# Retention block: keys turned once, and the two halves of the score work assigned to query heads 0-7 and 8-15

## The diff under test

`kr` holds each key head once, `kT` has four tiles of 128 columns instead of eight. Slot 2j + r of `kr` holds key head 4r + j, and slot 2j + r of `qr` holds query head 8r + j, so that after the transposes the lower half of the partitions holds query heads 0-7 with key heads 0-3 and the upper half query heads 8-15 with key heads 4-7. The rotary turn is written by two instructions for the queries (8 heads each) and one for the keys; the transposes and their copies go in three groups instead of four. The weights take four instructions of four heads each, since two neighbouring query heads share a decay and an instruction reads every decay once.

```diff
@@ -888,12 +888,12 @@
         qkr = m.sb("qkr", [P, ROT, RD])
         qks = m.sb("qks", [P, ROT, RD])
         qr = m.sb("qr", [P, QH, RD])
-        kr = m.sb("kr", [P, KVH, 2, RD])
+        kr = m.sb("kr", [P, KVH, RD])
         vx = m.sb("vx", [P, NB, KVH, RD + 1])
         gate = m.sb("gate", [P, 6, KVH])
         cut = m.sb("cut", [P, KVH, P])
         decay = m.sb("decay", [P, KVH, P])
-        qT, kT = m.sb("qT", [P, KVH, P]), m.sb("kT", [P, KVH, P])
+        qT, kT = m.sb("qT", [P, KVH, P]), m.sb("kT", [P, KVH // 2, P])
         s_abs, u = m.sb("s_abs", [P, QH, P]), m.sb("u", [P, QH, P])
         um, ru = m.sb("um", [P, QH]), m.sb("ru", [P, QH])
         aT = m.sb("aT", [P, QH, P])
@@ -959,7 +959,7 @@
                             pe.wait_ge(w_in[g], 16)
                         else:
                             if g == 0:
-                                pe.wait_ge(S["qk_copied"], 4 * b)
+                                pe.wait_ge(S["qk_copied"], 3 * b)
                             if g == 1:
                                 pe.wait_ge(S["decay_exp"], 2 * b)
                         if g >= 2:
@@ -973,13 +973,13 @@
 
                     pe.wait_ge(S["proj_read"], (b + 1) * NPJ)
                     after(pe, S["y_copied"], 2 * (b - 1))
-                    for i in range(4):
-                        src = qr if i < 2 else kr
-                        flat = src[:].rearrange("p h d -> p (h d)") if i < 2 else src[:].rearrange("p h r d -> p (h r d)")
-                        if i % 2 == 0:
-                            pe.wait_ge(S["rotated"], 2 * b + i // 2 + 1)
-                        if i >= 2:
-                            pe.wait_ge(S["qk_copied"], 4 * b + i - 1)
+                    for i in range(3):
+                        flat = (qr if i < 2 else kr)[:].rearrange("p h d -> p (h d)")
+                        if i == 0:
+                            pe.wait_ge(S["rotated"], 3 * b + 2)
+                        if i == 2:
+                            pe.wait_ge(S["rotated"], 3 * b + 3)
+                            pe.wait_ge(S["qk_copied"], 3 * b + 1)
                         for j in range(4):
                             at = ((i % 2) * 4 + j) * P
                             last = pe.transpose(ps[4 + i % 2][:, j * P:(j + 1) * P], flat[:, at:at + P], k["ident"][:])
@@ -994,13 +994,13 @@
                                   start=True, stop=True).then_inc(S["decay_made"], 1)
 
                 def scores(b):
-                    pe.wait_ge(S["qk_copied"], 4 * b + 4)
+                    pe.wait_ge(S["qk_copied"], 3 * b + 3)
                     after(pe, S["num_read"], 4 * b)
                     pe.wait_ge(S["xT"], NB)
                     for r in range(2):
                         for h in range(KVH):
                             last = pe.matmul(ps2[r][:, h * P:(h + 1) * P], qT[r * RD:(r + 1) * RD, h, :],
-                                             kT[r * RD:(r + 1) * RD, h, :], start=True, stop=True)
+                                             kT[r * RD:(r + 1) * RD, h // 2, :], start=True, stop=True)
                         last.then_inc(S["scores"], 1)
 
                 def numerators(b):
@@ -1063,7 +1063,7 @@
 
                     act.wait_ge(S["proj"], b * NPJ + g + 1)
                     if g == 0:
-                        after(act, S["rotated"], 2 * b)
+                        after(act, S["rotated"], 3 * b)
                     src = ps[5 + g % 2]
                     if g < 3:
                         ins = nc.scalar.copy(qk[:, g * 8:(g + 1) * 8, :], src[:].rearrange("p (h d) -> p h d", d=RD))
@@ -1081,8 +1081,8 @@
                     nc.scalar.activation(gate[:, 4, :], gate[:, 3, :], ACT.Ln).then_inc(S["l_gate"], 1)
 
                 def keep_qk(b):
-                    for i in range(4):
-                        act.wait_ge(S["qk_turned"], 4 * b + i + 1)
+                    for i in range(3):
+                        act.wait_ge(S["qk_turned"], 3 * b + i + 1)
                         dst = (qT if i < 2 else kT)[:, (i % 2) * 4:(i % 2 + 1) * 4, :].rearrange("p h t -> p (h t)")
                         nc.scalar.copy(dst, ps[4 + i % 2][:]).then_inc(S["qk_copied"], 1)
 
@@ -1095,7 +1095,7 @@
                 def magnitudes(b):
                     for r in range(2):
                         act.wait_ge(S["scores"], 2 * b + r + 1)
-                        nc.scalar.activation(s_abs[:, r:QH:2, :], ps2[r][:].rearrange("p (h s) -> p h s", s=P), ACT.Abs,
+                        nc.scalar.activation(s_abs[:, r * KVH:(r + 1) * KVH, :], ps2[r][:].rearrange("p (h s) -> p h s", s=P), ACT.Abs,
                                              scale=float(RD) ** -0.5).then_inc(S["abs"], 1)
 
                 def squares(b):
@@ -1175,10 +1175,12 @@
                     dve.wait_ge(S["e_gate"], b + 1)
                     nc.vector.tensor_scalar_add(gate[:, 3, :], gate[:, 2, :], 1.0).then_inc(S["gate_1"], 1)
                     s.wait()
-                    after(dve, S["qk_turned"], 4 * b)
-                    nc.vector.tensor_tensor(qr[:], qkr[:, 0:QH], qks[:, 0:QH], ALU.add).then_inc(S["rotated"], 1)
-                    s.mark(nc.vector.tensor_tensor(kr[:, :, 0, :], qkr[:, QH:ROT], qks[:, QH:ROT], ALU.add))
-                    nc.vector.tensor_tensor(kr[:, :, 1, :], qkr[:, QH:ROT], qks[:, QH:ROT], ALU.add).then_inc(S["rotated"], 1)
+                    after(dve, S["qk_turned"], 3 * b)
+                    for r in range(2):
+                        mine = slice(r * KVH, (r + 1) * KVH)
+                        nc.vector.tensor_tensor(qr[:, r:QH:2, :], qkr[:, mine], qks[:, mine], ALU.add).then_inc(S["rotated"], 1)
+                    halves = [tile[:, QH:ROT].rearrange("p (r j) d -> p r j d", r=2) for tile in (qkr, qks)]
+                    nc.vector.tensor_tensor(kr[:].rearrange("p (j r) d -> p r j d", r=2), halves[0], halves[1], ALU.add).then_inc(S["rotated"], 1)
                     s.wait()
                     dve.wait_ge(S["l_gate"], b + 1)
                     s.then(nc.vector.scalar_tensor_tensor(out=gate[:, 5, :], in0=gate[:, 0, :], scalar=0.0, in1=gate[:, 4, :],
@@ -1193,8 +1195,10 @@
                     s.then(nc.vector.tensor_tensor(decay[:], decay[:], causal[:].unsqueeze(1).to_broadcast([P, KVH, P]), ALU.mult))
                     for r in range(2):
                         dve.wait_ge(S["abs"], 2 * b + r + 1)
-                        s.mark(nc.vector.scalar_tensor_tensor(out=u[:, r:QH:2, :], in0=s_abs[:, r:QH:2, :], scalar=1e-30,
-                                                              in1=decay[:], op0=ALU.add, op1=ALU.mult))
+                        for e in range(2):
+                            heads, mine = slice(r * KVH + e, (r + 1) * KVH, 2), slice(r * KVH // 2, (r + 1) * KVH // 2)
+                            s.mark(nc.vector.scalar_tensor_tensor(out=u[:, heads, :], in0=s_abs[:, heads, :], scalar=1e-30,
+                                                                  in1=decay[:, mine, :], op0=ALU.add, op1=ALU.mult))
                     s.wait()
 
                     s.then(nc.vector.tensor_reduce(um[:], u[:], AX.X, ALU.max))
```

## The computation

```python
def _L0_attn_ref(x, w_attn, w_proj, ln_w):      # x: (4, 128, 512), hq = 16, h = 8, d = 64, r = 2, DEG = 2
    qkvg = x @ w_attn
    q = qkvg[..., :hq * d].reshape(B, T, hq, d)
    k = qkvg[..., hq * d:(hq + h) * d].reshape(B, T, h, d)
    v = qkvg[..., (hq + h) * d:QKV].reshape(B, T, h, d)
    log_g = jax.nn.log_sigmoid(6.906768 + qkvg[..., QKV:])
    q = _rope(q)
    k = _rope(k)
    k = jnp.repeat(k, r, axis=2)
    v = jnp.repeat(v, r, axis=2)
    log_G = jnp.repeat(jnp.cumsum(log_g, axis=1), r, axis=2).transpose(0, 2, 1)
    s = jnp.einsum('bthd,bshd->bhts', q, k) * scale
    logits = DEG * jnp.log(jnp.abs(s) + 1e-30) + log_G[:, :, :, None] - log_G[:, :, None, :]
    logits = jnp.where(mask, logits, -jnp.inf)
    m = jax.lax.stop_gradient(jnp.max(logits, axis=-1, keepdims=True))
    a = jnp.where(mask, jnp.exp(logits - m), 0.0)
    num = jnp.einsum('bhts,bshd->bthd', a, v)
    den = jnp.sum(a, axis=-1).transpose(0, 2, 1)
    y = num / (den[..., None] + 1e-06)
    mu = jnp.mean(y, axis=-1, keepdims=True)
    var = jnp.mean((y - mu) ** 2, axis=-1, keepdims=True)
    y = (y - mu) / jnp.sqrt(var + 1e-09) * ln_w
    return y.reshape(B, T, hq * d) @ w_proj
...
x = x + _L0_attn_ref(_layernorm(x, axis=-1), L0_attn_w_attn, L0_attn_w_proj, L0_attn_ln_w)
```

## Where the time went without the edit

| | |
|---|---|
| median of 3 runs | 2299.49 us (2297.78 to 2305.55) |
| profiled execution: time, span | 2300.2 us, 2298.5 us |
| mean granted TensorE clock | 0.962 |
| TensorE busy over the span | 2112.4 us (92%) |
| VectorE busy | 1433.2 us (62%) |
| ScalarE busy | 1359.0 us (59%) |

### One profiled run, no edit

One profiled execution on the slowest core, in us unless ns is written; L12 is line 12 of the kernel. 1 busy time (PEld: TensorE's weight loads), 2 busy tenths in 40 slices (PEclk: granted clock), 3 DMA queues, 4 the chain that ended last, 5 costly groups with the idle time before them and its releaser, 6 DMA issues. The chain is left out here.

```text
span 2298.5 us, 37877 instructions
## 1 busy us (share of the span) xinstructions
PE 2112.4 (92%) x14761; PEld 1635.5 (71%) x14761; DVE 1433.2 (62%) x2424; ACT 1359.0 (59%) x2596; POOL 294.6 (13%) x268
## 2 busy tenths in 40 slices
PE   5999999999978977899999979999999999865798
PEld 3788788788855545688888846887887888654676
DVE  6555455555553864499999955555555554577687
ACT  3566566566643433388888824665665666542675
POOL 1011112121110000100000211111111121102001
PEclk8999999999998987899999999999999999987899
DMA  4001001010004003499999830101010100022897
GB/s 156 20 20 38 19 20 38 20 38 20 20 1 180 1 1 131 196 392 365 364 353 363 306 126 18 38 20 38 20 38 20 38 20 20 1 74 109 330 345 255
DMA packets 54161, 262.35 MB, mean 114 GB/s; under 512 B 9560, under 2 KB 9944, under 8 KB 27616
## 3 DMA queue, kind: packets, MB, share of 16 engines
q1 hardware_dynamic: 47680, 244.71, 28.5%
q0 software_dynamic: 2560, 8.39, 1.1%
q10 hardware_dynamic: 3744, 6.82, 0.8%
HBM read 243.91 MB, written 15.99 MB: 113 GB/s over the span
## 5 line engine op out<-in xcount | busy, mean ns | idle before, releaser
L576 DVE COPY c_pt<-bank 128x512 f32<-128x512 f32 x256 | 177.1, 692 | 553.6 <-PE bank L388 553.5
L779 ACT ACTIVATE c_pr<-wide,c_nmax 128x512 f32<-128x512 f32 x512 | 349.3, 697 | 161.2 <-DVE c_nmax L568 85.4
L257 POOL TENSOR_TENSOR c_clo<-c_raw,c_chi 128x512 fp32r<-128x512 f32 x120 | 153.9, 1285 | 1019.5 <-ACT c_chi L748 1019.5
L388 PE MATMUL bank<-ident,c_pr 128*128 128x128 f32 x2048 | 266.9, 273 | 3.3 <-DVE c_pt L576 2.6
L388 PEld LDWEIGHTS bank<-ident,c_pr 128*128 128x128 f32 x2048 | 239.5, 141 | 37.5 <-DVE c_pt L576 3.5
L762 ACT ACTIVATE c_khi<-bank,c_cols 128x512 fp32r<-128x512 f32 x128 | 88.0, 688 | 244.6 <-PE bank L94 244.6
L1775 DVE TENSOR_TENSOR moe_wlo<-moe_raw,moe_whi 128x2048 fp32r<-128x2048 f32 x97 | 219.3, 2285 | 19.4 <-ACT moe_whi L1638 19.4
L92 PE MATMUL bank<-c_wv_hi,c_chi 128*128 128x512 f32 x512 | 215.6, 421 | 14.4 <-DVE c_clo L507 13.1
L92 PE MATMUL bank<-c_chi,c_wk_hi 128*128 128x512 f32 x512 | 213.7, 417 | 3.3 <-DVE c_klo L554 1.7
L94 PE MATMUL bank<-c_wv_hi,c_clo 128*128 128x512 f32 x512 | 202.8, 396 | 0.0
L94 PE MATMUL bank<-c_chi,c_wk_lo 128*128 128x512 f32 x512 | 201.9, 394 | 0.0
(11 more groups left out here) (383 smaller groups left out, 4060.4 us busy)
## 6 DMA issues: line engine op xcount, KB each, us to landing
moe_hr<-in_L_ffn_w SPq DMA_DIRECT2D x68, 1024.0 KB, 7.1
moe_raw<-in_L_ffn_w SPq DMA_DIRECT2D x52, 1024.0 KB, 7.7
c_raw<-in_ctx SPq DMA_DIRECT2D x30, 1024.0 KB, 4.9
moe_raw<-in_L_ffn_we_gate SPq DMA_DIRECT2D x15, 1024.0 KB, 7.4
moe_raw<-in_L_ffn_we_up SPq DMA_DIRECT2D x15, 1024.0 KB, 6.6
moe_raw<-in_L_ffn_we_down SPq DMA_DIRECT2D x15, 1024.0 KB, 7.2
slot_outputs<-moe_ob ACTq DMA_DIRECT2D x26, 256.0 KB, 7.3
ret_w<-in_L_attn_w_attn SPq DMA_DIRECT2D x4, 1024.0 KB, 9.3
```

The lines of the kernel that those rows point to most:

```text
L257: nc.gpsimd.tensor_tensor(clo[:, g % 2, c, :], raw[:, c, :], f32(chi[:, g % 2, c, :]), ALU.subtract) \
L388: last = pe.transpose(TB[n % 2][:, h * P:(h + 1) * P], pr[:, u % 2, h, n * P:(n + 1) * P], k["ident"][:])
L576: nc.vector.tensor_copy(pt[:, n, :], TB[0][:]).then_inc(pt_dve, 1)
L779: nc.scalar.activation(pr[:, u % 2, h, :], S[h][:], ACT.Exp, bias=nmax[:, b % 2, i, at:at + 1], scale=-1.0 if masked else 1.0, accum_out=d ...
```

## A guess before measuring

TensorE (92% busy) bounds the whole span, but VectorE's chain counts in the changed stage after block 0; -0.8, -0.25, -0.54 and -0.25 us for blocks 0 to 3 sum to -1.8 us, giving 2297.7 us, range 2294 to 2303.

## On the chip

The edit hardly moved the run time (-0.17%).

| | before | after |
|---|---|---|
| median of 22 runs each | 2299.52 us (2294.28 to 2305.55) | 2295.06 us (2291.07 to 2299.47) |
| ratio after to before, 95% interval | | 0.9983 (0.9976 to 0.9991) |
| profiled execution: time, span | 2300.2, 2298.5 us | 2298.72, 2297.0 us |
| mean granted TensorE clock | 0.962 | 0.962 |

A ratio of 0.9983 is 3.9 us (2.1 to 5.5); the two medians themselves lie 4.5 us apart. The groups by line of the kernel after, 700 to 860 us (busy us, mean ns, idle before), answer to the earlier trace rows; L1181 writes the queries, L1183 the keys, L1200 the weights.

What follows compares the result with a forecast made beforehand.

Steps and rivals of the forecast that it cites:

- block 0: Key transposes before the decay sums: half of 1.94 us for eight at the lower clock gone, less 0.14: -0.8 us.
- the weights: On VectorE, four pieces of 512 elements make an estimated 2.74 us against 2.45 for two instructions: 0.29 us more per block.
- VectorE's rotary turn: Per block on VectorE: three pieces of 512 elements make 2.06 us against 2.60, so 0.54 us less.
- the blocks with exposed weights: Blocks 1 and 3: VectorE's chain gains 0.54 us and pays 0.29 for the weights, -0.25 us each.
- TensorE's saved transposes: Four of 0.31 us fewer per block (1.25 us); in blocks 1 to 3 they only lengthen TensorE's waits for VectorE.
- Which blocks pay: Blocks 1 and 3 pay 0.29 us for longer weights; block 2 keeps -0.54 us, as projections after its scores cover them.
- the later queries: On VectorE the queries are complete 0.14 us later, taken off the gain in block 0.

## Looking back

### Why the prediction held in its range and failed on block 0 and the weights

The forecast was 2297.7 us, 1.8 us less than before, in a range of 2294 to 2303; the median came out at 2295.06 us. By the ratio, 0.9983 (0.9976 to 0.9991), that is 3.9 us less. A second set of runs of the same kernel gave 0.9989 (0.9979 to 0.9999), or 2.5 us.

**What the change takes out, and why.** The main cause is VectorE's rotary turn, which got 0.54 us shorter per block because the keys are written once. In block 1 of the kernel before, 2.35 us passed from the start of the queries' sums to the next gate instruction (VectorE's timeline: start us, us, instruction):

```profile
745.69 1.23 DVE L1179 TENSOR_TENSOR ret_qr<-ret_qkr,ret_qks 128x1024 f32<-128x1024 f32 x1
746.84 0.69 DVE L1180 TENSOR_TENSOR ret_kr<-ret_qkr,ret_qks 128x512 f32<-128x512 f32 x1
747.44 0.69 DVE L1181 TENSOR_TENSOR ret_kr<-ret_qkr,ret_qks 128x512 f32<-128x512 f32 x1
748.04 0.16 DVE L1184 SCALAR_TENSOR_TENSOR ret_gate<-ret_gate 128x8 f32<-128x8 f32 x1
```

and 1.81 us in the kernel after:

```profile
743.77 1.29 DVE L1181 TENSOR_TENSOR ret_qr<-ret_qkr,ret_qks 128x512 f32<-128x512 f32 x2
744.98 0.68 DVE L1183 TENSOR_TENSOR ret_kr<-ret_qkr,ret_qks 128x512 f32<-128x512 f32 x1
745.58 0.16 DVE L1186 SCALAR_TENSOR_TENSOR ret_gate<-ret_gate 128x8 f32<-128x8 f32 x1
```

A block is counted here from its first gate addition on VectorE to that of the next block, and block 3 up to its numerators, the transposes of the squared weights. With the second write of the keys put back and nothing else, blocks 1, 2 and 3 grew by 0.62, 0.60 and 0.62 us at once. Less the longer weights, where those are exposed, blocks 1 and 2 and block 3 up to its numerators are 0.41, 0.52 and 0.41 us shorter, and the numbers repeated within 0.01 us in every profile of a kernel with this VectorE work. Block 0 adds 0.36 us of its own or, where the clock stays at full, 0.54 (below). The sum is 1.7 to 1.9 us, 0.07 to 0.08%; the forecast had 1.8. That the two lie so close is partly luck: block 0 was put too high, at 0.8 us, and the blocks with exposed weights too low, at 0.25 us each for 0.41.

**TensorE's saved transposes: the step held in blocks 1 to 3.** The forecast said that four transposes fewer per block would only lengthen waits for VectorE there. With the four put back these blocks kept their lengths to 0.01 us, and the waits in front of the scores and of the decay sums shrank from 0.96 to 0.53 us. So the four take 0.43 us at full clock, not the 1.25 us that the forecast got by adding up four durations of 0.31. An engine that is 92% busy over the kernel, and 95% in the middle of this stage, had room for them all the same.

**The weights: the term was mis-sized.** The forecast added up durations, four of 0.685 us against two of 1.22, and charged 0.29 us. In block 1 the two took 2.36 us together and the four 2.50:

```profile
762.09 2.36 DVE L1196 SCALAR_TENSOR_TENSOR ret_u<-ret_s_abs,ret_decay 128x1024 f32<-128x1024 f32 x2
```

```profile
759.63 2.50 DVE L1200 SCALAR_TENSOR_TENSOR ret_u<-ret_s_abs,ret_decay 128x512 f32<-128x512 f32 x4
```

That is 0.14 us, because the next of these instructions starts some 0.08 us before the end of the one ahead (four in 2.50 us start (2.50 - 0.685) / 3 = 0.605 us apart). So blocks 1 and 3 gained 0.41 us, not 0.25. Which blocks pay was right: block 2 gained 0.52, nearly the whole 0.54, as TensorE's projections cover the longer weights there. By the trace a piece of 512 elements takes 0.685 us and one of 1024 takes 1.224, so every instruction carries an estimated 2 x 0.685 - 1.224 = 0.146 us that does not shrink with its size. The Trainium skill, "VectorE: DVE Perf Modes", section "The TRN2 errata — SBUF-src ops pay a fixed extra latency per instruction", states such a fixed cost per instruction and an add of N float32 elements at (N + 151) / 0.96 ns, which is 691 ns for 512 and by estimate 1224 ns for 1024. The trace agrees within 1%: the adds of the rotary turn took 684 to 688 and 1226 ns.

**Block 0: the step that failed.** The forecast gave it 0.8 us: half of eight key transposes at the lower clock, less 0.14 for the later queries, and it took the low clock as fixed. Neither held. In the first pair of profiles the block was 1.70 us shorter, and most of that was the clock. The changed kernel gave 28.52 us in one profile and 29.79 in another, and 29.40 with the keys written twice on VectorE, which delays nothing in this block; in all three TensorE had been idle for 4.2 us ahead of the transposes. TensorE's timeline shows the first query transposes and the scores of block 0, in the kernel before:

```profile
716.85 1.94 PE L985 MATMUL bank<-ident,ret_qr 128*128 128x128 f32 x8 [4.13 <-DVE ret_qr L1179]
...
723.43 3.50 PE L1002 MATMUL wide<-ret_kT,ret_qT 64*128 64x128 f32 x32
```

and in the kernel after:

```profile
716.70 1.94 PE L985 MATMUL bank<-ident,ret_qr 128*128 128x128 f32 x8 [4.21 <-DVE ret_qr L1181]
...
721.50 3.50 PE L1002 MATMUL wide<-ret_kT,ret_qT 64*128 64x128 f32 x32
```

In the table below, the time at the low clock is that at a granted clock of 0.50 in the profile's windows; half of it is taken off in the last column, as work at 0.50 takes about twice as long (the eight query transposes 1.94 us, and 1.04 in block 1 at 1.0):

| kernel | key transposes | from the first query transpose to the scores, us | of it at the low clock, us | less half of the low part, us |
|---|---|---|---|---|
| before | 8 | 6.58 | 5.95 | 3.60 |
| changed, four transposes put back | 8 | 6.59 | 5.98 | 3.60 |
| changed | 4 | 4.80 | 3.25 | 3.18 |
| changed, keys written twice | 4 | 5.68 | 5.02 | 3.17 |
| changed, once more | 4 | 6.08 | 5.81 | 3.18 |

The last column depends on the number of transposes alone, and from the scores to the next block's gate addition 18.45 us pass in every profile. So the four saved are worth 0.43 us here, as at full clock, and not the 0.97 of half of eight at the lower clock: the low stretch went on past them in all five profiles, and the decay sums behind them moved up into it (3.06 us in the kernel before, 3.41 in the changed kernel's second profile). The queries came 0.07 us later, not 0.14, for the reason given for the weights. That leaves 0.36 us of the 1.70 to the change, and (5.95 - 3.25) / 2 = 1.35 to the shorter low stretch. In the second profile of the changed kernel the low part was almost as long as before (5.81 us for 5.95), and the block was only 0.43 us shorter. What sets the length of the low stretch is not shown; eight key transposes came with 6.8 us of it in all, and four with 6.8 and 3.4. With the clock at full in both kernels the block took 28.00 and 27.46 us, 0.54 less: 0.60 us from the first query transpose to the scores (4.36 against 3.76), less 0.06 for the later queries. What the 0.60 has beyond the 0.43 goes with VectorE, for whose decay rows the weight load of the sums there waited 0.23 us in the kernel before. The Trainium skill, "TensorE: Matmul & The Clock Gate", section "What's actually happening", says that the monitor behind the clock runs free of the kernel, so that the same kernel has differing numbers of cold products from run to run; these profiles agree, with the same products 3.25 and 5.81 us at the low clock.

**What stays open.** The 1.7 to 1.9 us that the blocks show lie inside the interval of the second set of runs (0.2 to 4.8 us) and just below that of the first (2.1 to 5.5 us). A low stretch in block 0 that is shorter more often with the change would add to them on average, but two profiles of the changed kernel cannot show whether it is. Elsewhere executions differ by more than the change is worth: the rest of block 3 took from 18.74 to 22.95 us, by how long the clock stayed low there. With 14 transposes in the idle time ahead of block 0 the kernel before ran at 0.9986 and the changed one at 0.999 and 1.000 of the kernel before, so with them the times show no gain from the change, and no run says why.

### What to carry to other kernels

Ask of every saved instruction which engine ends the wait behind it: here VectorE's 0.54 us per block counted in blocks 1 to 3 and TensorE's transposes only in block 0, although TensorE was the busier. Price a run of short instructions on one engine from start to start, not by their durations: four transposes of 0.31 us were worth 0.43 us, also in the stretch at the lower clock, where the next work took their place. Where a change is worth 0.1%, compare the distances between fixed instructions in several traces, and leave out stretches at the lower clock: those outside it repeated to 0.01 us while whole runs of one kernel spread over 8 us and more.

### What the runs showed of the hardware

Fourteen transposes of a 128 x 128 tile with nothing to wait for took 1.69 us together, though a single one is shown with 0.27 us: they start (1.69 - 0.27) / 13 = 0.11 us apart. Placed in the idle time ahead of block 0, they ended 2.60 to 2.67 us ahead of the next work, so they shortened the idle time but did not remove it. In two profiles the clock stayed at 1.0 through block 0; in a third it was at 0.50 from 715.9 to 719.3 us, with TensorE at work, and the block was 1.65 us longer (29.11 for 27.46).
